# Second attention of a four-stage kernel: row maxima split from PSUM, turned in 32x32 blocks and sent to the query stack by four transfers a group

## The chip, the cores and the metric

The kernel runs on one core of a Trainium2 chip. The metric is the device time of one execution in microseconds (us), median of the runs shown. All data fit in the core's SBUF; the matrix engine (PE), the vector engine (DVE), the scalar engine (ACT), GpSimd (POOL) and the queue of SyncE (SP) work side by side and meet through semaphores, on which an instruction waits (`wait_ge`) before it starts. Each engine runs its instructions in program order.

## The reference

A chain of four blocks on an image batch of 2 x 32 x 32 tokens with 128 channels: L0 (neighbourhood attention), L1 (depthwise 3x3 convolution), L2 (full attention) and L3 (Fourier mixing, Galerkin attention, MLP). The change touches L2 alone:

```
q = _to_heads(_conv1x1(x, Wq, bq), N_HEADS)        # 8 heads of 16 channels
k = _to_heads(_conv1x1(xp, Wk, bk), N_HEADS)       # xp: x with a reflected border of 3
v = _to_heads(_conv1x1(xp, Wv, bv), N_HEADS)
energy = jnp.einsum('bhdq,bhdk->bhqk', q, k)
attn = jax.nn.softmax(energy, axis=-1)
out = jnp.einsum('bhdk,bhqk->bhdq', v, attn)
return gamma * out + x
```

The softmax needs the largest score of each query and head. The kernel computes the scores twice: once to find the maxima, once transposed, with the maximum subtracted inside the product, to take the exponentials.

## The kernel before

**Stacks.** For each of four blocks b (2 images x 2 groups of four heads) a stack of 128 partitions holds queries and keys: `stack(b)[rows, 0, pr, :]` the queries and `[rows, 1, pr, :]` the keys, where pr is a pair of heads and each head e of a pair has a half of 64 partitions. A number is split into a high and a low part, so that products of rounded parts (fp32r) keep the precision; three parts of 16 channels fill 48 partitions of a half. Partitions 48 and 49 carry the negated maximum (high and low) on the query side and ones on the key side. `stkr` is the tile of blocks 0 to 2, `stk3r` of block 3. Block 0 is written by ACT and DVE; for blocks 1 to 3, POOL writes ones and zeros (`blank`), splits the projected values into `nhi` and `nlo` (`natural`), and SP copies them into the stack with 24 transfers of 64 KB each (L527).

**Groups and periods.** There are 16 groups m (block, pair, half of the queries: `phase(m)`) of 8 periods each, 128 periods r in all (`PERIODS`). In a period PE issues, in this order (loop over q at the end of the PE program, where p = q - AHEAD): one second product S(2p), the two first products F(r) with r = q, the second product S(2p+1), and four value products V of period p-2 (shown as 8 matmuls, in tiles of 32 columns). So the second products of a group stand AHEAD = 12 periods behind its first products. S and F are the matmuls `ps<-stkr`, V is `ps<-r_p,r_v`.

**Who does what.** F(r) fills one of two slots of PSUM (two banks each); DVE takes the maxima out of it (L1488, one 128x1024 reduction a period, into `mx`). S fills one of three banks; ACT takes the exponential (L1333). V adds into bank 7, which ACT empties once a group (L1337).

**Maxima of a group.** After the eighth reduction, `maxima(m)` on DVE combines the halves into `ps` (L1464) and writes the negated maximum as high and low part (L1470, L1472) into `zmax`, which is zero elsewhere. The slot of the group's last first product is free when L1472 has ended. Two periods later PE turns `zmax` with four transposes (`l2_turn`, L821) into a PSUM slot, and DVE adds the slot into the group's query stack (L1494). The first S of the group waits for that addition. The order of all this is made by `l2_order()`: ("first", r), ("max", m) one period and a bit behind the group's end, and other work of `L2_JOBS` at given periods, among it the projections "nproj" for blocks 2 and 3 at periods 44 and 60, and "values" of image 1 at 47. All but the loose ones take their turn in the two slots (`slot_free`).

Of the kernel before, what the change touches and what calls it, by code (L numbers as in the profile page):

```python
# [25 lines left out]
C = 128  # L26
# [3 lines left out]
TILE = 512  # L30
# [8 lines left out]
PARTS = 3 * HD  # L39
# [145 lines left out]
AHEAD = 12  # L185
# [3 lines left out]
           44: (("nproj", 2, 0), ("nproj", 2, 1)), 47: (("values", 1, 0), ("values", 1, 1)), 60: (("nproj", 3, 0), ("nproj", 3, 1))}  # L189
# [8 lines left out]
def l2_order():  # L198

    order, ends = [], []  # L200
    for r in range(PERIODS + 2):
        if r < PERIODS:
            order.append(("first", r, 0))
        if r % 8 == 1 and r > 8:
            order.append(("max", r // 8 - 1, 0))
        order += L2_JOBS.get(r, ())
        ends.append(len(order))
    slot, done, freed, at, c, p, f = [], [], [], {}, -1, 0, 0
    for kind, i, k in order:
        loose = kind in LOOSE or (kind, i) in (("values", 0), ("nproj", 1))  # L210
        c += not (loose or k)
        p += kind in ("first", "max")
        f += kind == "max" or kind == "first" and i % 8 < 7
        slot.append(-1 if loose else slot[at[kind, i, 0]] if k else c)
        done.append(p)
        freed.append(f)
        at[kind, i, k] = len(slot) - 1
    return order, slot, done, freed, at, ends
# [15 lines left out]
def build(nc, io):  # L234
# [4 lines left out]
    with ctx:  # L239
# [242 lines left out]
        order, slot, taken, freed, at, ends = l2_order()  # L482
# [10 lines left out]
        def _(sp):  # L493
# [22 lines left out]

            for b in range(1, NB):
                sp.wait_ge(sem("nlo"), b)
                sp.wait_ge(sem("blank"), 4 if b == 1 else 12)
                for head in range(HG):  # L520
                    pr, e = head // 2, head % 2
                    for a in range(2):
                        rows = slice(64 * a + HD * head, 64 * a + HD * (head + 1))
                        for r in range(3):
                            src = (nlo if r == 2 - a else nhi)[rows, :].bitcast(F32)
                            dst = stack(b)[64 * e + HD * r:64 * e + HD * (r + 1), a, pr, :]
                            sp.dma_start(dst.bitcast(F32), src).then_inc(sem(f"stk2_{b}"), 16)  # L527
# [9 lines left out]
        def _(pe):  # L537
# [252 lines left out]
            def slot_free(c):  # L790
# [4 lines left out]
                if kind == "first" and i % 8 == 7:  # L795
                    pe.wait_ge(sem("zmax"), i // 8 + 1)
                elif kind in ("first", "max"):
                    pe.wait_ge(sem("p1"), freed[e])
# [5 lines left out]
            def l2_first(r, bank):  # L804
# [6 lines left out]
                q0 = qh * TILE + 128 * qt  # L811
                for e in (1, 0):
                    rows = slice(64 * e, 64 * e + PARTS)
                    last = mm(ps[:, bank + e, :], stack(b)[rows, 0, pr, q0:q0 + 128], stack(b)[rows, 1, pr, tile(kh)])
                last.then_inc(sem("s1_2"), 1)

            def l2_turn(m, bank):
                pe.wait_ge(sem("zmax"), m + 1)
                for qt in range(4):
                    o = TILE * (m % 2) + C * qt  # L820
                    last = nc.tensor.transpose(ps[:, bank, C * qt:C * (qt + 1)], zmax[:, o:o + C], ident)  # L821
                last.then_inc(sem("s1_2"), 1)

            def l2_entry(e):
# [6 lines left out]
                elif kind == "max":  # L831
                    l2_turn(i, bank)
# [27 lines left out]
            def l2_second(u):  # L860
                m, c, e = u // 16, u // 2 % 8, u % 2
                b, pr, qh = phase(m)
                if u % 16 == 0:
                    pe.wait_ge(sem("p1"), freed[at["max", m, 0]])
# [9 lines left out]
                rows = slice(64 * e, 64 * e + PARTS + 2)  # L874
# [19 lines left out]
            for q in range(PERIODS + AHEAD + 2):  # L894
# [10 lines left out]
                if q < PERIODS + 2:  # L905
                    for e in range(first + 1 if q < PERIODS else ends[q - 1], ends[q]):
# [548 lines left out]
        def _(dve):  # L1455
            v = nc.vector

            def maxima(m, bank):
                w = ps[:, bank, 0:8]
                half = slice(TILE * (m % 2), TILE * (m % 2 + 1))  # L1460
                z, zr = (a[:, half].rearrange("p (g x) -> p g x", x=64) for a in (zmax, zmaxr))
                dve.wait_ge(sem("p1"), freed[at["first", 8 * m + 7, 0]])
                dve.wait_ge(sem("p8"), m + 1)
                v.tensor_reduce(w, mx[:, 16 * (m % 2):16 * (m % 2) + 16].rearrange("p (k g) -> p g k", k=2), AXIS.X, ALU.max).then_inc(sem("m16"), 1)  # L1464
                dve.wait_ge(sem("m16"), m + 1)
                if m > 1:
# [15 lines left out]
            def l2_entry(e):  # L1482
# [8 lines left out]
                elif kind == "max":  # L1491
# [299 lines left out]
        def _(pool):  # L1791
# [298 lines left out]
```

## Time and profile before

| what | value |
|---|---|
| time, median of 3 runs | 524.76 us (523.55 to 525.94) |
| span of the profiled execution | 522.8 us; its own time is not listed apart, the median is 1.96 us above its span |
| second attention in that span | first products from about 150 to 344 us, last value product at 359 us |
| busy in the whole span | PE 494 us (94%), DVE 383 (73%), ACT 349 (67%), POOL 117 (22%) |
| granted clock of PE | 0.99 on average, 0.50 in a stretch near 180 us |

A row of a timeline gives the start and the length of one instruction, or of several equal ones that follow each other (x8), and in brackets how long the engine sat idle before it and who released it. The chain is the work that ended last, followed back. PE's rows count a matmul as busy until its modelled end, so a PE that is busy all the time may still have small waits hidden in longer rows.

### The profile page before, as it was taken

How to read it: one execution, taken by the hardware profiler on the slowest of the kernel's cores; microseconds unless marked ns; L12 is line 12 of the kernel's file. 1: busy time of each engine (PE TensorE's matmuls, PEld its weight loads, DVE VectorE, ACT ScalarE, POOL GpSimd, SP SyncE). 2: the span in 40 equal slices, each digit the busy share in tenths (PEclk: the TensorE clock that was granted, in tenths of full speed). 3: DMA queues.
4: the chain of work that ended last, by engine and by line, in shares of the span. 5: the costliest groups of instructions: out<-in, count | busy, mean ns of one | idle time of the engine just before them, and what ended most of it. 6: DMA issues, size and time to landing. Idle time of an engine off the chain costs nothing.

```text
span 522.8 us, 10651 instructions
## 1 busy us (share of the span) xinstructions
PE 493.7 (94%) x4142; PEld 274.3 (52%) x4142; DVE 383.4 (73%) x739; ACT 348.8 (67%) x671; POOL 116.6 (22%) x110
## 2 busy tenths in 40 slices
PE   5899999999998999999999999999979999799997
PEld 2676676665443343343333334335565486655785
DVE  2566766557767899969799999988437646948996
ACT  2788888988444678768688887784747535437452
POOL 4010000122599797040203000014190000000000
PEclk9999999999999799999999999999999999989999
DMA  8900000000003400024250000004000000000011
GB/s 285 408 7 2 1 3 1 2 2 3 0 0 54 69 1 2 1 40 84 35 87 2 1 2 2 1 1 181 31 4 0 2 1 1 0 0 2 1 41 40
DMA packets 5522, 18.31 MB, mean 35 GB/s; under 512 B 1632, under 2 KB 1760, under 8 KB 5088
## 3 DMA queue, kind: packets, MB, share of 16 engines
q1 hardware_dynamic: 5472, 17.63, 11.9%
q8 instruction: 33, 0.54, 0.4%
q14 instruction: 17, 0.14, 0.1%
HBM read 11.86 MB, written 1.05 MB: 25 GB/s over the span
## 4 chain that ended last, share of the span: by engine, by line
PE 79%; DVE 7%; ACT 6%; POOL 4%; issue 3%; DMA 1%; SPq 0%; ACTq 0%; POOLq 0%; DVEq 0%
PE ps L471 70%; PE ps L631 7%; PE ps L821 2%; POOL stk3r L1843 1%; DVE mx L1488 1%; POOL stkr L1843 1%; ACT r_p L1147 1%; ACT r_p L1149 1%; POOL r_o L1823 1%; DVE r_p L1699 1%; DVE hidlo L1782 1%; ACT r_p L1333 1%; DMA xt<-in_xT 1%; DVE r_prt L1703 1%; ACT r_p L1183 1%
## 5 line engine op out<-in xcount | busy, mean ns | idle before, releaser
L1488 DVE TENSOR_REDUCE mx<-ps 128x2 f32<-128x1024 f32 x128 | 155.1, 1222 | 18.0 <-PE ps L471 16.8
L1333 ACT ACTIVATE r_p<-ps 128x512 f32<-128x512 f32 x256 | 140.1, 598 | 40.3 <-PE ps L471 37.3
L471 PE MATMUL ps<-r_p,r_v 128*32 128x256 f32 (+3 forms) x1344 | 95.2, 369 | 0.7 <-ACT r_o L1337 0.4
L471 PE MATMUL ps<-stkr 50*128 50x512 f32 (+1 forms) x384 | 86.4, 461 | 2.4 <-DVE mx L1488 1.1
L1569 DVE CUSTOM_DVE_ANT_0 r_p<-ps,r_tab 128x209 f32<-128x209 f32 (+1 forms) x128 | 45.0, 401 | 31.6 <-PE ps L471 31.6
L471 PEld LDWEIGHTS ps<-stkr 48*128 48x128 f32 (+1 forms) x384 | 35.7, 188 | 52.0 <-ACT r_p L1333 25.0
L1175 ACT ACTIVATE r_p<-r_p,mx 128x209 f32<-128x209 f32 (+1 forms) x128 | 57.5, 486 | 6.9 <-DVE mx L1569 6.5
L471 PEld LDWEIGHTS ps<-r_p,r_v 128*32 128x32 f32 (+3 forms) x1344 | 28.2, 109 | 50.2 <-ACT r_p L1333 23.4
L631 PEld LDWEIGHTS ps<-cst,r_p 128*95 128x95 f32 (+2 forms) x320 | 35.9, 148 | 17.7 <-issue 8.5
L631 PE MATMUL ps<-cst,r_p 128*95 128x128 f32 (+2 forms) x320 | 43.8, 276 | 1.5 <-ACT r_p L1183 1.0
L1183 ACT ACTIVATE r_p<-ps 95x512 f32<-95x512 f32 (+2 forms) x48 | 28.3, 589 | 9.0 <-PE ps L631 8.7
L1451 ACT ACTIVATE r_stk<-ps,vec 128x512 f32<-128x512 f32 x32 | 21.6, 690 | 18.8 <-PE ps L471 18.0
L471 PE MATMUL ps<-stk3r 50*128 50x512 f32 (+1 forms) x128 | 30.4, 459 | 0.0
L1577 DVE COPY r_p<-ps 95x512 f32<-95x512 f32 (+1 forms) x32 | 22.0, 686 | 10.9 <-PE ps L631 10.9
L1823 POOL TENSOR_TENSOR r_o<-r_o,r_stk 128x512 f32<-128x512 f32 x8 | 10.1, 1275 | 77.9 <-ACT r_stk L1241 77.9
L471 PE MATMUL ps<-xt,w 128*128 128x512 f32 (+1 forms) x40 | 19.6, 673 | 4.4 <-DMA xt<-in_xT 4.4
L1927 POOL TENSOR_TENSOR r_o<-r_o,r_stk 128x512 f32<-128x512 f32 x6 | 7.7, 1286 | 72.0 <-DVE r_stk L1512 72.0
L471 PE MATMUL ps<-r_stk 16*128 16x266 f32 (+1 forms) x256 | 21.9, 411 | 1.7 <-ACT r_stk L1165 1.7
L1782 DVE TENSOR_TENSOR hidlo<-r_stk,hidhi 128x512 fp32r<-128x512 f32 x32 | 22.2, 692 | 1.1
L471 PE MATMUL ps<-cst,r_stk 128*32 128x64 f32 (+5 forms) x392 | 19.3, 256 | 3.1 <-issue 3.1
L471 PE MATMUL ps<-r_o,cst 64*128 64x256 f32 (+1 forms) x88 | 19.7, 445 | 0.2 <-ACT r_o L1195 0.2
L471 PEld LDWEIGHTS ps<-cst,r_stk 128*32 128x32 f32 (+3 forms) x392 | 17.2, 128 | 5.0 <-issue 4.0
(211 smaller groups left out, 781.6 us busy)
## 6 DMA issues: line engine op xcount, KB each, us to landing
r_tab<-in_tab SPq DMA_DIRECT2D x4, 836.0 KB, 13.4
r_tab<-in_w SPq DMA_DIRECT2D x1, 2688.0 KB, 10.1
stkr<-nhi SPq DMA_DIRECT2D x32, 64.0 KB, 2.4
cst<-in_cst SPq DMA_DIRECT2D x1, 1252.5 KB, 18.3
r_tab<-in_tab SPq DMA_DIRECT2D x2, 532.0 KB, 7.2
r_tab<-in_tab SPq DMA_DIRECT2D x1, 1064.0 KB, 9.9
xt<-in_xT SPq DMA_DIRECT2D x4, 256.0 KB, 6.9
stkr<-nlo SPq DMA_DIRECT2D x16, 64.0 KB, 2.4
```

The costliest lines, as they stand in the source:

```text
L471: return nc.tensor.matmul(out, lhsT, rhs, start=start, stop=stop, **kw)
L631: last = nc.tensor.transpose(ps[0:n, 4 + kb % 2, C * h:C * (h + 1)], score[:, u % 2, h, o:o + n], ident)
L821: last = nc.tensor.transpose(ps[:, bank, C * qt:C * (qt + 1)], zmax[:, o:o + C], ident)
L1175: nc.scalar.activation(score[:, u % 2, h, 0:n], score[:, u % 2, h, 0:n], ACT.Exp, bias=mx[:, HG * (u % 2) + h:HG * (u % 2) + h + 1], scale ...
L1183: nc.scalar.activation(pt[0:n, 3 * (u % 2) + kb, :], ps[0:n, 4, :], ACT.Copy).then_inc(sem("ptA"), 1)
L1333: nc.scalar.activation(pa2[:, u % 12, :], ps[:, l2_bank(u), :], ACT.Exp).then_inc(sem("exp2"), 1)
L1451: nc.scalar.activation(hidraw[:, cnt % GRING, :], ps[:, cnt % 6, :], ACT.Gelu, bias=vv(f"bup{cnt % FF}")).then_inc(sem("gelu"), 1)
L1488: v.tensor_reduce(mx[:, o:o + 2], ps[:, bank:bank + 2, :], AXIS.X, ALU.max).then_inc(sem("p1" if i % 8 < 7 else "p8"), 1)
L1569: v.tensor_tensor_reduce(score[:, u % 2, h, 0:n], ps[:, h, 0:n], table(rb, half, HG * g + h), -1.0, 3.0e38, ALU.add, ALU.min, mx[:, i:i + ...
L1577: v.tensor_copy(pt[0:n, 3 * (u % 2) + 1, :], ps[0:n, 5, :]).then_inc(sem("ptD"), 1)
L1782: v.tensor_tensor(hidlo[:, s, :], hidraw[:, g, :], hidhi[:, s, :].bitcast(F32), ALU.subtract).then_inc(sem("hidlo"), 1)
L1823: g.tensor_tensor(og(i), og(i), rec(i), ALU.mult).then_inc(sem("og0"), 1)
```

## The change

- `maxima(m)` writes the two parts densely into a small tile `split_max` (8 numbers x 2) and then one 32x32 block transpose (L1474 of the changed kernel) writes `turned_max`: 4 partitions (head e, part) in each block of 32 hold the maxima as rows. The semaphore `turned` tells SP.
- SP sends each group's maxima with four transfers of 4 x 4 x 32 numbers (2 KB in pieces of 128 bytes) to partitions 16, 40, 64 and 88 of the query stack (`max_rows`), and `rows_in` tells PE. The first S of the group waits for `rows_in`.
- PE's four transposes a group, the slot that they took, and DVE's addition L1494 are gone; so is the clearing of `zmax`.
- The parts of a half lie at partitions 0, 17, 41 (e = 0) and 1, 25, 41 (e = 1), between the rows of the maxima; F and S read 57 partitions instead of 48 and 50. `blank` clears all 128 partitions, with 2 instructions a block instead of 4.
- SP's 24 copies a block are cut into stretches (`between`), with the four transfers of a group behind a given copy.
- AHEAD is 13 instead of 12, and "nproj" of block 2 stands at period 40 instead of 44.

```diff
-AHEAD = 12
+AHEAD = 13
...
-           44: (("nproj", 2, 0), ("nproj", 2, 1)), 47: (("values", 1, 0), ("values", 1, 1)), 60: (("nproj", 3, 0), ("nproj", 3, 1))}
+           40: (("nproj", 2, 0), ("nproj", 2, 1)), 47: (("values", 1, 0), ("values", 1, 1)), 60: (("nproj", 3, 0), ("nproj", 3, 1))}
...
+            def max_rows(m):
+                b, pr, qh = phase(m)
+                if m:
+                    sp.wait_ge(sem("rows_in"), 64 * m)
+                sp.wait_ge(sem("turned"), m + 1)
+                for k in range(4):
+                    sp.dma_start(stack(b)[MAX_AT, 0, pr, tile(qh)].bitcast(F32).rearrange("r (q b i) -> r q b i", q=4, b=4)[:, :, k, :],
+                                 turned_max[32 * k:32 * k + 4, m % 2, :].rearrange("r (q i) -> r q i", q=4)).then_inc(sem("rows_in"), 16)
+
+            between = {(1, 6): 0, (1, 24): 1, (2, 8): 5, (2, 19): 6, (3, 10): 8, (3, 22): 9}
...
+                            copies += 1
+                            if (b, copies) in between:
+                                max_rows(between[b, copies])
+                for m in ((2, 3, 4), (7,), range(10, PH))[b - 1]:
+                    max_rows(m)
...
-            def l2_turn(m, bank):
-                pe.wait_ge(sem("zmax"), m + 1)
-                for qt in range(4):
-                    o = TILE * (m % 2) + C * qt
-                    last = nc.tensor.transpose(ps[:, bank, C * qt:C * (qt + 1)], zmax[:, o:o + C], ident)
...
-                    pe.wait_ge(sem("p1"), freed[at["max", m, 0]])
+                    pe.wait_ge(sem("rows_in"), 64 * (m + 1))
...
-                v.tensor_scalar(zr[:, :, PARTS], w, -1.0, None, ALU.mult).then_inc(sem("zhi"), 1)
...
-                v.scalar_tensor_tensor(zr[:, :, PARTS + 1], w, -1.0, z[:, :, PARTS], ALU.mult, ALU.subtract).then_inc(sem("zmax"), 1)
+                if m:
+                    dve.wait_ge(sem("turned"), m)
+                v.tensor_scalar(split_max[:, :, 0], w, -1.0, None, ALU.mult).then_inc(sem("zhi"), 1)
+                dve.wait_ge(sem("zhi"), m + 1)
+                v.scalar_tensor_tensor(split_max[:, :, 1], w, -1.0, split_max[:, :, 0].bitcast(F32), ALU.mult, ALU.subtract).then_inc(sem("p1"), 1)
+                dve.wait_ge(sem("p1"), 8 * m + 8)
                 if m > 1:
+                    dve.wait_ge(sem("rows_in"), 64 * (m - 1))
+                v.transpose(turned_max[:, m % 2, :].rearrange("p (q x) -> p q x", q=4),
+                            split_max[:, :, :].bitcast(F32).rearrange("p (q e) a -> p q (e a)", q=4).unsqueeze(2).to_broadcast([C, 4, 8, 4])).then_inc(sem("turned"), 1)
...
-                elif kind == "max":
-                    b, pr, qh = phase(i)
-                    dve.wait_ge(sem("s1_2"), taken[e])
-                    v.tensor_tensor(stack(b)[:, 0, pr, tile(qh)], ps[:, bank, :], stack(b)[:, 0, pr, tile(qh)].bitcast(F32), ALU.add).then_inc(sem("p1"), 1)
...
-                    for rows in (slice(32, 64), slice(96, 128)):
...
-                        g.memset(stack(b)[rows, a, :, :].bitcast(F32), float(a)).then_inc(sem("blank"), 1)
...
+                    g.memset(stack(b)[:, a, :, :].bitcast(F32), float(a)).then_inc(sem("blank"), 1)
```

DVE's program around the end of group 2, before; `mx<-ps` is the reduction of a period, `zmaxr` the tile `zmax`:

```order
L1488 TENSOR_REDUCE mx<-ps 128x2 [waits s1_2] x6
L1464 TENSOR_REDUCE ps<-mx 128x8 [waits p8,p1]
L1470 TENSOR_SCALAR zmaxr<-ps 128x8 [waits s1_2,m16]
L1472 SCALAR_TENSOR_TENSOR zmaxr<-ps,zmaxr 128x8 [waits zhi]
L1488 TENSOR_REDUCE mx<-ps 128x2 [waits s1_2] x2
L1494 TENSOR_TENSOR stkr<-ps,stkr 128x512 [waits s1_2]
```

The same place in the changed kernel; `r_tab` is where `turned_max` lies:

```order
L1491 TENSOR_REDUCE mx<-ps 128x2 [waits s1_2] x8
L1464 TENSOR_REDUCE ps<-mx 128x8 [waits p8,p1]
L1468 TENSOR_SCALAR split_maxr<-ps 128x8 [waits turned,m16]
L1470 SCALAR_TENSOR_TENSOR split_maxr<-ps,split_maxr 128x8 [waits zhi]
L1474 STREAM_TRANSPOSE r_tab<-split_maxr 128x128 [waits rows_in,p1]
```

The 128x512 addition two reductions later is gone; a 128x128 block transpose stands right behind L1470, ahead of the next reduction, and waits for it.

PE's program one period behind the end of group 3, before; `32x256` are the value products, the F behind the zmax wait is F(33):

```order
L471 MATMUL ps<-stkr 128x512 [waits zmax]
L471 MATMUL ps<-stkr 128x512
L471 MATMUL ps<-stkr 128x512 [waits exp2]
L471 MATMUL ps<-r_p,r_v 32x256 [waits exp2]
L471 MATMUL ps<-r_p,r_v 32x256 x3
L821 MATMUL ps<-cst,zmaxr 128x128 [waits zmax,p1]
L821 MATMUL ps<-cst,zmaxr 128x128 x3
L471 MATMUL ps<-stkr 128x512 [waits exp2]
```

The changed kernel, at the first S of a group:

```order
L468 MATMUL ps<-r_p,r_v 32x256 x3
L468 MATMUL ps<-stkr 128x512 [waits exp2,rows_in]
L468 MATMUL ps<-stkr 128x512 [waits p1]
L468 MATMUL ps<-stkr 128x512
L468 MATMUL ps<-stkr 128x512 [waits exp2]
L468 MATMUL ps<-r_p,r_v 32x256 [waits exp2]
```

No transposes stand between the value products and the next S any more; the wait for the maxima is on `rows_in`, and behind it on PE stand the next F, S and V.

SP's program for block 2 in the changed kernel (before, the 24 copies followed each other with no wait between them):

```order
L535 DMA stkr<-nhi 16x1024 [waits blank,nlo]
L535 DMA stkr<-nhi 16x1024
L535 DMA stkr<-nlo 16x1024
L535 DMA stkr<-nhi 16x1024
L535 DMA stkr<-nlo 16x1024
L535 DMA stkr<-nhi 16x1024 x3
L520 DMA stkr<-r_tab 4x4x32 [waits turned,rows_in]
L520 DMA stkr<-r_tab 4x4x32 x3
L535 DMA stkr<-nlo 16x1024
```

The transfers of a group's maxima wait in the queue for `turned`, and the copies behind them wait with them.

## Rows read from the trace of the kernel before

**Rows 1.** The page, part 4: share of the chain by engine, by line.

```profile
PE 79%; DVE 7%; ACT 6%; POOL 4%; issue 3%; DMA 1%; SPq 0%; ACTq 0%; POOLq 0%; DVEq 0%
PE ps L471 70%; PE ps L631 7%; PE ps L821 2%; POOL stk3r L1843 1%; DVE mx L1488 1%; POOL stkr L1843 1%; ACT r_p L1147 1%; ACT r_p L1149 1%; POOL r_o L1823 1%; DVE r_p L1699 1%; DVE hidlo L1782 1%; ACT r_p L1333 1%; DMA xt<-in_xT 1%; DVE r_prt L1703 1%; ACT r_p L1183 1%
```

**Rows 2.** The chain, 255 to 350 us: start, length, what.

```profile
269.43 10.65 PE ps L471 x95
280.08 0.59 PE ps L821 x4
```

**Rows 3.** Timeline, 198 to 218 us: start, length, engine, line, operation, count, idle before.

```profile
207.60 0.64 PE L471 MATMUL ps<-r_p,r_v 128*32 128x256 f32 x8
207.71 6.21 DVE L1488 TENSOR_REDUCE mx<-ps 128x2 f32<-128x1024 f32 x5 [0.24 <-PE ps L471]
...
211.92 0.74 PE L471 MATMUL ps<-stkr 50*128 50x512 f32 x4
...
213.83 0.64 PE L471 MATMUL ps<-r_p,r_v 128*32 128x256 f32 x8
...
214.44 0.17 DVE L1472 SCALAR_TENSOR_TENSOR zmaxr<-ps,zmaxr 128x8 fp32r<-128x8 f32 x1
214.53 2.35 DVE L1488 TENSOR_REDUCE mx<-ps 128x2 f32<-128x1024 f32 x2
...
215.33 0.64 PE L471 MATMUL ps<-r_p,r_v 128*32 128x256 f32 x8
...
216.79 0.68 DVE L1494 TENSOR_TENSOR stkr<-ps,stkr 128x512 fp32r<-128x512 f32 x1
...
217.60 0.64 PE L471 MATMUL ps<-r_p,r_v 128*32 128x256 f32 x8
```

**Rows 4.** Timeline, 140 to 180 us, the start of the second products.

```profile
171.22 5.74 DVE L1488 TENSOR_REDUCE mx<-ps 128x2 f32<-128x1024 f32 x5
...
172.48 0.93 PE L471 MATMUL ps<-stkr 50*128 50x512 f32 x5 [0.92 <-DVE mx L1488]
```

**Rows 5.** Groups of VectorE by form, 150 to 370 us: busy, mean ns, idle before.

```profile
L1512 DVE STREAM_TRANSPOSE r_stk<-r_stk 128x512 f32<-128x512 f32 x7 | 5.0, 712 | 0.2
...
L1512 DVE STREAM_TRANSPOSE r_stk<-r_stk 128x256 f32<-128x256 f32 x2 | 0.9, 446 | 0.1
```

**Rows 6.** Timeline, 140 to 180 us, POOL, PE and SP's queue.

```profile
148.72 7.38 POOL L1843 MEMSET stk3r<- 32x2048 f32 x4
...
158.74 1.96 PE L471 MATMUL ps<-x,cst 128*128 128x512 f32 x4 [0.65 <-POOL x L1900]
...
159.65 2.35 POOL L1877 TENSOR_TENSOR nlo<-r_prt,nhi 128x1024 fp32r<-128x1024 f32 x1
...
162.03 1.22 SPq L527 DMA_DIRECT2D stkr<-nhi  x2
...
163.29 0.59 SPq L527 DMA_DIRECT2D stkr<-nlo  x1
```

**Rows 7.** Transfers that write stkr, SP's queue: last line, issue to landing.

```profile
DMA to landing us min/median/max: 2.2/2.4/3.6
```

**Rows 8.** Timeline, 345 to 372 us, after the last first product.

```profile
345.95 0.17 DVE L1472 SCALAR_TENSOR_TENSOR zmaxr<-ps,zmaxr 128x8 fp32r<-128x8 f32 x1
...
349.60 0.51 PE L471 MATMUL ps<-stk3r 50*128 50x512 f32 x2
...
350.61 0.50 PE L471 MATMUL ps<-stk3r 50*128 50x512 f32 x2
```

**Rows 9.** Stretches: us, busy of PE, PEld, DVE, ACT, POOL; clock, DMA share, GB/s.

```profile
171.00:174.00 3.00, 1.87 (x10) 0.89 (x9) 3.00 (x4) 2.69 (x4) 0.29 (x1) 1.00 0.62 104
174.00:183.00 9.00, 9.00 (x54) 3.36 (x53) 7.13 (x9) 5.66 (x11) 8.49 (x6) 0.62 0.31 53
```

**Rows 10.** Timelines, 190 to 250 and 216 to 234 us: POOL, PE.

```profile
203.91 2.37 POOL L1897 TENSOR_TENSOR x<-x,r_tab 128x1024 f32<-128x1024 f32 x1
...
220.64 1.98 PE L471 MATMUL ps<-x,w 128*128 128x512 f32 x4
```

More of the change, by code:

```diff
@@ L38 @@
 NEG = -float(2 ** 100)
-PARTS = 3 * HD
+PART_AT = ((0, 17, 41), (1, 25, 41))
+STACKED = 57
+MAX_AT = slice(16, 89, 24)
 NPAIR = NH // 2
@@ L200, in l2_order @@
     order, ends = [], []
[L201 to L205, printed above, removed]
+    for r in range(PERIODS):
+        order.append(("first", r, 0))
         order += L2_JOBS.get(r, ())
         ends.append(len(order))
-    slot, done, freed, at, c, p, f = [], [], [], {}, -1, 0, 0
+    slot, done, at, c, p = [], [], {}, -1, 0
     for kind, i, k in order:
@@ L211, in l2_order @@
         c += not (loose or k)
-        p += kind in ("first", "max")
-        f += kind == "max" or kind == "first" and i % 8 < 7
+        p += kind == "first"
         slot.append(-1 if loose else slot[at[kind, i, 0]] if k else c)
         done.append(p)
-        freed.append(f)
         at[kind, i, k] = len(slot) - 1
-    return order, slot, done, freed, at, ends
+    return order, slot, done, at, ends
 W3 = [("wq3", C), ("wk3", C), ("wv3", C), ("wo3", C), ("lkg", C), ("lkb", C), ("aw1", 2048), ("aw2", 512),
@@ L481, in build @@
         DEN, BC, HB, CEN, VAR = {20: 0, 22: 1, 24: 2, 26: 3}, {21: 0, 23: 1, 31: 2, 33: 3}, {25: 0, 28: 1}, {27: 0, 30: 1}, {29: 0, 32: 1}
-        order, slot, taken, freed, at, ends = l2_order()
+        order, slot, taken, at, ends = l2_order()
         conv_end = len(PE_TAPS) - 1
@@ L794, in slot_free @@
                 kind, i, k = order[e]
[L795 to L798, printed above, removed]
+                if kind == "first":
+                    pe.wait_ge(sem("p1"), taken[e])
                 elif kind == "nproj":
@@ L873, in l2_second @@
                     pe.wait_ge(sem("exp2"), u - 2)
-                rows = slice(64 * e, 64 * e + PARTS + 2)
+                rows = slice(64 * e, 64 * e + STACKED)
                 mm(ps[:, l2_bank(u), :], stack(b)[rows, 1, pr, 128 * c:128 * c + 128],
@@ L904, in _ @@
                     l2_values(p - 2)
-                if q < PERIODS + 2:
-                    for e in range(first + 1 if q < PERIODS else ends[q - 1], ends[q]):
+                if q < PERIODS:
+                    for e in range(first + 1, ends[q]):
                         l2_entry(e)
@@ L1459, in maxima @@
                 w = ps[:, bank, 0:8]
-                half = slice(TILE * (m % 2), TILE * (m % 2 + 1))
-                z, zr = (a[:, half].rearrange("p (g x) -> p g x", x=64) for a in (zmax, zmaxr))
-                dve.wait_ge(sem("p1"), freed[at["first", 8 * m + 7, 0]])
+                dve.wait_ge(sem("p1"), 8 * m + 7)
                 dve.wait_ge(sem("p8"), m + 1)
@@ L1992, in triple @@
         out = np.zeros((w.shape[0], NPAIR, 2, 64), f)
-        for r in range(3):
-            out[..., HD * r:HD * (r + 1)] = w.reshape(w.shape[0], NPAIR, 2, HD)
+        for e in range(2):
+            for o in PART_AT[e]:
+                out[:, :, e, o:o + HD] = w.reshape(w.shape[0], NPAIR, 2, HD)[:, :, e]
         return out.reshape(w.shape[0], -1)
@@ L2020, in pack @@
         one = np.zeros((C, 1), f)
-        one[[48, 49, 112, 113]] = j
+        one[MAX_AT] = j
         low_ = np.zeros((C, 1), f)
         for e in range(2):
-            low_[64 * e + HD * part:64 * e + HD * (part + 1)] = 1.0
+            low_[64 * e + PART_AT[e][part]:64 * e + PART_AT[e][part] + HD] = 1.0
         v["ls_" + w_[1]] = low_
```

32 lines of the change are left out of this document (13 added, 19 removed).

## The prediction, made before the changed kernel was run

> **What bounds the kernel now.** I read the chain of waits first. It is PE's for 79% of the span, and 2% of the span are the transposes of L821 [rows 1]. In the quiet part of the second attention (groups 8 to 14) the chain stays on PE and repeats itself: 10.65 us of products and 0.59 us of transposes, 11.24 us a group [rows 2]. The timeline of one such group, read from one value product V to the next, shows what the 11.24 us are made of [rows 3]. From 207.60 to 213.83 lie five undisturbed periods of 1.246 us, with ACT's emptying of bank 7 in one of them; I take 1.24 for a period. The sixth takes 1.50 (213.83 to 215.33), the seventh 2.27 (215.33 to 217.60), the eighth again 1.24. A group is thus 8 x 1.24 = 9.92, 0.03 for bank 7, and 1.29 lost at its seam: 0.26 in the sixth period and 1.03 in the seventh.
>
> The reader should see what those two are. In the sixth, F(8m+9) wants the slot of F(8m+7), whose bank holds the maxima until L1472 has ended (214.44 + 0.17 = 214.61). In the seventh stand the four transposes (0.59), and 0.44 of waiting for slots: DVE starts its next reduction only at 214.53, and the turn has taken one of the two slots.
>
> DVE looks like a second bound, with reductions 1.24 us apart (6.21 / 5, [rows 3]). It is not: where it has a backlog five of them take 5.74 us, so one can start every 1.13 us ((5.74 - 1.22) / 4, 1.22 being the length of one; [rows 4]). In the quiet part it waits for PE, and a period is PE's own length.
>
> **The change part by part.** A group's end is the period of F(8m+7); in rows 3 it begins at 211.92.
>
> *PE's transposes* go: 0.59 us a group, on the path [rows 2].
>
> *L1494 on DVE* goes, 0.68 us at 216.79 [rows 3]. *A block transpose* comes, of 128 columns. The nearest rows are 712 ns for 512 columns and 446 ns for 256 [rows 5]: 266 ns for 256 more, so 0.31 us for 128 (bounds: 0.18, were only the fixed part left, and 0.45, were 128 no shorter than 256). It waits for L1472: 214.61, some 0.04 for the semaphore, 214.65 to 214.96. The next reduction starts 0.08 before its predecessor's end, as at 214.53: at 214.88 instead of 214.53, and ends at 216.10.
>
> *What is left of the seam.* F(8m+9) still waits 0.26 for L1472. The next F would stand at about 215.95 (a V at 215.33, 0.57 to the next S, a little more) and needs the slot that the reduction until 216.10 frees: 0.15 us (0 with the shortest transpose, 0.3 with the longest). The reduction after that starts at 216.01, and its slot is asked for a full period later: no wait. So the seam falls from 1.29 to 0.41 and a group from 11.24 to 10.36, a gain of 0.88. DVE then needs some 10.1 us a group (seven steps of 1.13, one of 1.22, and 0.95 from the last reduction's end to the next start, 213.93 to 214.88): it fits, with 0.3 to spare.
>
> *The way by SP* replaces the way by PE. SP takes up a semaphore in 0.03 us (nlo ends at 162.00, the first copy starts at 162.03) and issues a copy every 0.63 us (two from 162.03 to 163.29) [rows 6]. A copy lands 2.4 us after its issue, 2.2 at least, 3.6 at most [rows 7]. No row shows a 4x4x32 transfer; the copies of 64 KB are the nearest, and I take their median and keep 2.2 and 3.6 as ends. Maxima turned at 214.96 are then in at 214.96 + 0.03 + 3 x 0.63 + 2.4 = 219.28. The first S of the group stands six periods behind the group's end (13 - 7): 211.92 + 6 x 1.24 + 0.41 + 0.03 = 219.80. The cover is 0.5 us, 0.7 at a landing of 2.2; at 3.6 it is overdrawn by 0.7. Queued behind that S on PE are F, S and V, and on them wait DVE and ACT: what comes late is paid in full, in each group.
>
> The page "DMA: Bandwidth & Descriptors" of the Trainium skill (Specifications) says that transfers below 512 B do not reach the line rate and are read, modified and written; 128-byte pieces would be such. The same page (Anatomy of one DMA) gives a fixed cost of about 2.0 us; with it in place of 2.4 the arrival is, as an estimate, 218.9, and the sum would be lower by 0.4, in the tail alone. No row here has pieces that small.
>
> *SP's queue.* A group's transfers also wait behind copies. Groups 5 and 6: 4 + 11 issues between one `turned` and the next, 9.5 us of 10.36. After group 6's: 4 + 5 issues and a landing, 8.1 us; F(64), which needs them, comes nine periods and a seam after that group's end, 9 x 1.24 + 0.41 - 3.04 (211.92 to 214.96) = 8.5 us after that `turned`. Groups 8 and 9: 4 + 12 issues, 10.1 us of 10.36. Groups 0 and 1: 4 + 18, 13.9 us; the first S of group 1 stands eight periods after the first S of all (172.48, [rows 4]), through the slow stretch below, so at about 172.5 + 9.9 + 3.4 = 185.8, and the rows are in at about 184. It fits everywhere, by 0.3 at the narrowest; a copy held up there costs once.
>
> *AHEAD 13 and "nproj" at 40.* "nproj" of block 2 needs POOL's convolution, which ends at 206.28; it stood at 220.64 [rows 10] and moves ahead by four periods and the gains so far, to about 212: no wait. One period more ahead means one more with F alone at the start and one more with S and V alone at the end, where a period lasts 1.01 us (349.60 to 350.61, [rows 8]).
>
> *The tail.* In the last group the cover is short. L1472 starts at 345.95, so turned at 345.95 + 0.17 + 0.04 + 0.31 = 346.47, in at 350.8. The first S of that group was at 349.60 [rows 8]; without the turn (0.59) and one period later it would be at 350.0. It waits until 350.8, and the end moves by +1.2 us against the last F (+1.0 with a landing of 2.2, +2.4 with 3.6).
>
> *The start.* POOL clears a block with two instructions for four: 3.7 of the 7.38 us at 148.72 go, and POOL's next addition is what PE waits for at 158.74, 0.65 us [rows 6]: -0.6 (0 to -0.65). The two seams of groups 0 and 1 lie where DVE has a backlog and the clock is low; I give them 0.6 together (0 to 2 x 0.88).
>
> *57 partitions* instead of 48 or 50: nothing, since the products stream the same 512 columns.
>
> **The sum.** Thirteen seams (groups 2 to 14) x 0.88 = -11.4, the start -1.2, the tail +1.2: -11.4. The profiled span becomes 522.8 - 11.4 = 511.4. The median stands 1.96 above that span, and I carry the same difference: 524.76 - 11.4 = **513.4 us**.
>
> **The rivals.** 0.5% (2.6 us) is about what a measurement of this kernel can tell from no change.
>
> (B) *The rows come late in every group.* For it: a cover of 0.5 us, no row of such a transfer, landings up to 3.6. Against it: the median of 2.4, and 2 KB are less to move than 64. With 3.6, fifteen groups lose 0.7 each: 513.4 + 10.5 = 523.9. With half of that, 518.7. The kernel is slower by over 0.5% (527.4) once each is 0.93 late: from a landing of 3.8 us, or an issue of 1.1 us in place of 0.63. The page's rule on small pieces would act at this place.
>
> (C) *DVE binds, and taking work off PE gives little.* If a reduction takes 1.25 from start to start, DVE needs 8 x 1.25 + 0.95 = 10.95 a group: a gain of 0.29, thirteen times, so 524.76 - 3.8 = 521.0 with start and tail cancelling. For it: the spacing of 1.24 in rows 3. Against it: 1.13 in rows 4.
>
> (D) *The clock.* From 174 to 183 PE was granted 0.62 on average, so the low one of its two levels for 6.8 of 9 us, after a stretch in which it was busy 1.87 of 3 us [rows 9]; that cost some 3.4 us. PE pauses no less there after the change, and I keep the stretch. Without it the time would be 510, unless group 1's rows then come late; with one more elsewhere, 517.
>
> **How the numbers follow.** Forecast (511 to 516) 0.63. B 0.18: below 522 in 0.11, even in 0.04, slower in 0.03. C 0.08, half of it faster by over 0.5%, half even. D 0.09, either way faster. A misreading of the seam that makes it slower, 0.02. Faster 0.63 + 0.11 + 0.04 + 0.09 = 0.87, same 0.04 + 0.04 = 0.08, slower 0.05. The range from 509.5 to 520 leaves out C, the worse half of B and the misreading, under 0.2.
>
> **What would show it.** Right: a group in the quiet part of 10.3 to 10.5 us, with one period of about 1.5 and one of about 1.4; a block transpose of 0.31 us; reductions 1.13 apart behind the seam and 1.24 later; SP's four issues 0.63 apart, landing within 2.4; PE waiting for SP's transfers in the last group alone. Wrong: PE waits for them in most groups, the four take longer to issue than copies do, or reductions stay 1.24 apart right behind the seam.

## The result, and the profile after

The changed kernel takes 510.95 us (median of 4 runs, 510.73 to 511.05); the kernel before, with one more run on the same chip, 525.3 us (523.55 to 525.94). The ratio is 0.970, with a 95% interval from 0.964 to 0.976. The forecast was 513.4 us, range 509.5 to 520. Ratios and medians leave out runs that are over 1.5% slower than the fastest of their kernel; three of the ten of e1, below, are such.

The page of the changed kernel gives the span, the busy time of the engines, the granted clock in 40 slices, and the shares of the chain by engine and by line:

```profile
span 509.1 us, 10593 instructions
PE 481.4 (95%) x4078; PEld 268.6 (53%) x4078; DVE 375.4 (74%) x739; ACT 347.4 (68%) x671; POOL 106.1 (21%) x103
PEclk9999999999999789999999999999999999699999
PE 61%; DVE 27%; ACT 6%; issue 3%; DMA 1%; POOL 0%; SPq 0%; DVEq 0%; ACTq 0%; POOLq 0%
```

Before, the chain was PE's for 79% and DVE's for 7% [rows 1]. Now a quarter of it lies on DVE, although DVE is busy for 8 us less. The chain through two seams of the quiet part shows how (start, length, what):

```profile
260.77 0.31 DVE r_tab L1474
261.08 6.85 DVE mx L1491 x6
267.94 1.23 DVE mx L1491
...
270.50 0.19 DVE ps L1464
...
270.91 0.18 DVE split_maxr L1470
...
271.11 0.31 DVE r_tab L1474
271.42 6.85 DVE mx L1491 x6
```

From block transpose to block transpose it is 10.34 us (271.11 - 260.77), where rows 2 had 11.24. The timeline of PE at that seam (V are the rows `r_p,r_v`, as in [rows 3]):

```profile
269.12 0.64 PE L468 MATMUL ps<-r_p,r_v 128*32 128x256 f32 x8
269.69 0.73 PE L468 MATMUL ps<-stkr 57*128 57x512 f32 x4
270.35 0.64 PE L468 MATMUL ps<-r_p,r_v 128*32 128x256 f32 x8
270.92 0.94 PE L468 MATMUL ps<-stkr 57*128 57x512 f32 x4
271.79 0.64 PE L468 MATMUL ps<-r_p,r_v 128*32 128x256 f32 x8
272.36 0.96 PE L468 MATMUL ps<-stkr 57*128 57x512 f32 x4
273.25 0.64 PE L468 MATMUL ps<-r_p,r_v 128*32 128x256 f32 x8
```

Two periods are longer than the rest, 1.44 (270.35 to 271.79) and 1.46 (to 273.25), against 1.23 ahead of them (269.12 to 270.35). The waits hide in matmul rows of 0.94 and 0.96 instead of 0.73. The seam thus loses 0.21 and 0.23 us, where it lost 1.29 [rows 3].

**Where the 13.7 us of the span went.** The stretches are read from the start of L1464 of a group (its maxima; the line moves by a few in some experiments) to that of another, and to the end of the last V. The third row is the changed kernel run again, later and on another chip (the experiment e11); experiments follow. A chip's own reference matters: the same kernel had 510.95 on one and 512.71 on another.

| kernel | up to group 0 | groups 0 to 2 | 2 to 15 | 15 to last V | rest | span | median |
|---|---|---|---|---|---|---|---|
| before | 165.47 | 26.08 | 153.97 | 13.89 | 163.39 | 522.8 | 525.3 |
| changed | 164.29 | 25.88 | 142.38 | 14.61 | 161.94 | 509.1 | 510.95 |
| e11 changed, again | 166.07 | 24.73 | 142.40 | 14.61 | 163.39 | 511.2 | 512.71 |
| e1 AHEAD 12 | 166.75 | 25.60 | 146.26 | 19.54 | 161.45 | 519.6 | 517.41 |
| e2 nproj at 44 | 165.47 | 25.89 | 144.10 | 14.60 | 159.94 | 510.0 | 513.63 |
| e3 transposes on PE | 165.00 | 26.62 | 144.41 | 15.54 | 161.53 | 513.1 | 517.5 |
| e4 block transpose twice | 165.27 | 24.96 | 145.00 | 14.78 | 162.99 | 513.0 | 515.53 |
| e5 late turn | 165.27 | 25.97 | 147.58 | 14.61 | 163.37 | 516.8 | 516.25 |
| e6 late turn, AHEAD 14 | 165.06 | 25.54 | 142.14 | 15.63 | 163.63 | 512.0 | 515.62 |
| e7 AHEAD 14 | 165.21 | 25.45 | 142.32 | 15.61 | 161.61 | 510.2 | 512.56 |
| e8 variance later | 166.28 | 24.58 | 142.39 | 14.63 | 163.72 | 511.6 | 512.32 |
| e9 clearing in four | 166.29 | 26.12 | 142.38 | 14.59 | 161.32 | 510.7 | 512.6 |
| e10 turn behind, AHEAD 14 | 165.66 | 25.49 | 139.96 | 15.58 | 163.31 | 510.0 | 511.8 |
| e12 split by reductions | 164.55 | 24.44 | 137.78 | 15.59 | 160.84 | 503.2 | 509.43 |

The column "2 to 15" is the instrument: where nothing in it was touched (changed, e8, e9, e11) it reads 142.38 to 142.40. The rest, whose code is the same in all, scatters from 159.9 to 163.7, the stretch up to group 0 by 2.5, and groups 0 to 2 by 2.2: a time apart by less than some 3 us is read from the columns, not from the medians. The rest goes largely with the granted clock of PE in it: from 430 to 470 us that was 0.96 in e2, e3 and e12 (rest 159.9, 161.5 and 160.8) and 0.83 in e8 and e10 (163.7 and 163.3). What decides it there, no run shows. Between the first two rows 11.59 of the 13.70 us come from groups 2 to 15, 0.2 from groups 0 to 2, -0.72 from the tail. The 1.18 up to group 0, the 0.2 and the 1.45 of the rest are no larger than that scatter.

### The profile page after: what moved, and what is told of

Same layout as the page of the kernel before. It is cut to its first block, busy times and chain, and to the rows that moved or that the text cites. A ratio compares the mean times of both kernels' runs of the same rounds, so it can differ in the third digit from the quotient of the medians.

```text
span 509.1 us, 10593 instructions
## 1 busy us (share of the span) xinstructions
PE 481.4 (95%) x4078; PEld 268.6 (53%) x4078; DVE 375.4 (74%) x739; ACT 347.4 (68%) x671; POOL 106.1 (21%) x103
## 3 DMA queue, kind: packets, MB, share of 16 engines
HBM read 11.86 MB, written 1.05 MB: 25 GB/s over the span
## 4 chain that ended last, share of the span: by engine, by line
PE 61%; DVE 27%; ACT 6%; issue 3%; DMA 1%; POOL 0%; SPq 0%; DVEq 0%; ACTq 0%; POOLq 0%
PE ps L468 52%; DVE mx L1491 21%; PE ps L644 7%; ACT r_p L1149 1%; ACT r_p L1151 1%; DVE hidlo L1781 1%; DVE r_tab L1474 1%; ACT r_p L1335 1%; DMA xt<-in_xT 1%; ACT r_p L1185 1%; DVE r_p L1698 0%; DVE ps L1464 0%; DVE r_prt L1702 0%; POOL x L1898 0%; DVE split_maxr L1468 0%
## 5 line engine op out<-in xcount | busy, mean ns | idle before, releaser
L1491 DVE TENSOR_REDUCE mx<-ps 128x2 f32<-128x1024 f32 x128 | 151.6, 1214 | 13.5 <-PE ps L468 13.1
L1335 ACT ACTIVATE r_p<-ps 128x512 f32<-128x512 f32 x256 | 138.6, 598 | 28.8 <-PE ps L468 21.5
L468 PE MATMUL ps<-stkr 57*128 57x512 f32 x384 | 84.0, 460 | 2.4 <-ACT r_prt L1313 0.9
L468 PEld LDWEIGHTS ps<-stkr 57*128 57x128 f32 x384 | 35.6, 189 | 53.7 <-ACT r_p L1335 33.8
L468 PE MATMUL ps<-stk3r 57*128 57x512 f32 x128 | 30.2, 454 | 0.2 <-DMA stk3r<-r_tab 0.2
L468 PEld LDWEIGHTS ps<-stk3r 57*128 57x128 f32 x128 | 12.5, 184 | 13.7 <-ACT r_p L1335 9.9
```

The lines of the kernel that those rows point to most:

```text
L468: return nc.tensor.matmul(out, lhsT, rhs, start=start, stop=stop, **kw)
L1335: nc.scalar.activation(pa2[:, u % 12, :], ps[:, l2_bank(u), :], ACT.Exp).then_inc(sem("exp2"), 1)
L1491: v.tensor_reduce(mx[:, o:o + 2], ps[:, bank:bank + 2, :], AXIS.X, ALU.max).then_inc(sem("p1" if i % 8 < 7 else "p8"), 1)
```

## The experiments

Edits are against the changed kernel. The runs e1 to e4 share one chip (before there 524.43 us), e5 to e8 another (526.86), e9 to e12 a third (523.86).

**e3: the four transposes put back on PE**, reading the identity and writing a bank of the second products, so that neither a slot nor L1494 comes back with them.

```diff
+                if u % 16 == 8:
+                    for qt in range(4):
+                        nc.tensor.transpose(ps[:, l2_bank(u), C * qt:C * (qt + 1)], ident, ident)
```

> The changed kernel, and in the middle of each group four transposes of the identity on PE, written into a bank that the next second product overwrites (the length of the removed ones, 0.59 us together, with no wait and no slot). Theory, PE sets the quiet period: each group pays 0.59, 16 of them 9 to 10 us: 519 to 521, groups of 10.9 us. Rival, DVE sets the period and PE has room: under 2 us more, 511 to 513, groups of 10.4.

Measured: ratio 0.985 (0.981 to 0.990) to before, groups of 10.49 us. The theory missed: 0.59 us of PE's work cost 0.15 a group, nearer to the rival's 10.4. PE's timeline at the seam of that run:

```profile
272.90 0.64 PE L468 MATMUL ps<-r_p,r_v 128*32 128x256 f32 x8
273.47 0.66 PE L878 MATMUL ps<-cst 128*128 128x128 f32 x4
274.06 0.73 PE L468 MATMUL ps<-stkr 57*128 57x512 f32 x4
274.72 0.64 PE L468 MATMUL ps<-r_p,r_v 128*32 128x256 f32 x8
275.29 0.73 PE L468 MATMUL ps<-stkr 57*128 57x512 f32 x4
```

The long rows of 0.94 and 0.96 are gone: all products take 0.73 again. The middle of a group's second products is, thirteen periods on, the period of F(8m+9): the transposes stand just where PE would wait for DVE, and take the place of the 0.44 of waiting: 10.34 + 0.59 - 0.44 = 10.49. So in the changed kernel the seam is DVE's, and PE has room there. The time says less: the profiled run, 514.91, is 4.0 above that of the changed kernel, 2.0 of it in groups 2 to 15; the other three runs, at a lower mean clock (0.974 to 0.980 for 0.987), take 517.4 to 518.5.

**e4: the block transpose done twice**, the second into spare columns.

```diff
+                v.transpose(r_tab[:, W3N + 2304:W3N + 2432].rearrange("p (q x) -> p q x", q=4),
+                            split_max[:, :, :].bitcast(F32)...to_broadcast([C, 4, 8, 4]))
```

> The changed kernel with the block transpose issued twice, the first time into an unused place (0.31 us more of DVE in each group, at the seam). Theory: DVE's stretch without reductions at the seam is paid on PE beyond what two slots of PSUM hide, so 0.25 to 0.31 in each of some fourteen groups: 514.5 to 515.5, groups of 10.6 us. Rival, DVE has some 0.3 us a group to spare and swallows it: 511 to 511.5, groups of 10.35 to 10.4.

Measured: ratio 0.983 (0.978 to 0.988), quiet groups of 10.53 (10.78 in two, in which DVE also stands idle for 0.3 behind L1464; why, the profile does not show). DVE's rows at a seam:

```profile
272.39 0.31 DVE L1474 STREAM_TRANSPOSE r_tab<-split_maxr 128x128 f32<-128x128 f32 x1
272.62 0.27 DVE L1476 STREAM_TRANSPOSE r_tab<-split_maxr 128x128 f32<-128x128 f32 x1
272.82 3.45 DVE L1493 TENSOR_REDUCE mx<-ps 128x2 f32<-128x1024 f32 x3
```

The second delays the next reduction by 0.20 (272.82 instead of 272.62), and the group grows by 0.19. What DVE spends there is paid in full.

**e1 and e7: one period of cover less, and one more** (`AHEAD = 12`, `AHEAD = 14`).

> The changed kernel with AHEAD 12 again, all else as changed. Theory: a group's rows are in some 0.9 us before the first second product that needs them (in the profile of the changed kernel group 10 is turned at 281.77, its fourth transfer starts at 284.01 and lands 1.71 later, at 285.72; that product stands at about 286.6). One period less (1.24) overdraws this by 0.35 to 0.4 in each of some fourteen groups: 516 to 517 us against 510.95, groups of 10.7 us in the quiet part, and PE waits for SP's transfers in most groups. Rival one, the cover is the 0.5 us that was forecast: overdrawn by 0.75, groups of 11.1, 521 us. Rival two, the arrival is hidden with a period to spare: 510 to 511.

> The changed kernel with AHEAD 14 alone. Theory: nothing in the groups, whose rows are in on time already; in the last group the wait of 0.7 us for the rows goes, and a period with S and V alone takes the place of a full one, some 0.9 more: 510.8 to 511.8. Rival, rows are late by a little in each group: 506 to 509.

e1 gave a ratio of 0.988 (0.984 to 0.992), groups of 10.62 to 10.75 and 146.26 in the column. PE now waits for the rows in most groups. The chain at a seam runs from DVE through SP's queue and the transfer to PE, and from PE's products back to DVE:

```profile
285.92 0.32 DVE r_tab L1474
...
286.31 0.71 SPq L520
...
287.80 0.64 SPq L520
...
288.48 1.69 DMA stkr<-r_tab
...
290.20 4.49 PE ps L468 x38
```

Its tail is what the theory had not reckoned with, 19.54 us for 14.61. In the last group PE stands 1.23 us for the rows, and the windows (PE, PEld, DVE, ACT and POOL busy with counts, then granted clock, DMA share, GB/s) show what follows:

```profile
341.00:344.00 3.00, 1.77 (x12) 0.63 (x12) 2.93 (x7) 1.54 (x4) 2.12 (x2) 0.93 0.01 2
...
350.00:353.00 3.00, 3.00 (x20) 0.97 (x20) 1.86 (x5) 1.71 (x4) 0.33 (x1) 0.50 0.02 5
```

After 1.77 busy of 3 us the clock falls to the lower of its two levels (1.2 of 2.4 GHz) for the rest of the attention, and a period there takes 1.73 (V at 344.02 and 345.75) where the tail of before had 1.01 [rows 8]. The ten runs of this kernel lie from 515.5 to 525.3, and the trace is of one of 521.4, so how many of them lost the clock there stays open. The three fastest (515.5 to 516.2) had a mean clock of 0.983, that one 0.970: by estimate (0.013 x 515 us x 2) 13 us less at the low level, about as long as this stretch. They are 5 us faster, near the 516 to 517 of the theory.

e7 left the groups at 10.34 and took PE's last wait for the rows away, against one period more at the end: 15.61 instead of 14.61. Its ratio is 0.978 (0.970 to 0.985). Thirteen is thus the right number for these groups, and the cover is between 0 and one period: e1 is overdrawn by 0.3 to 0.4 of 1.24, so it is about 0.9.

**e2: "nproj" of block 2 at period 44 again.**

```diff
-            40: (("nproj", 2, 0), ("nproj", 2, 1)), ...
+            44: (("nproj", 2, 0), ("nproj", 2, 1)), ...
```

> The changed kernel with the projection of block 2 at period 44 again instead of 40. Theory: SP works in order, so the maxima of group 5 stand behind the first 8 copies of block 2, and these now start four periods (5 us) later, at about 224 instead of 219; the rows of group 5 come some 3 us too late, the copies behind group 6's maxima press on F(64), and the seam of group 4 is no longer hidden under the projection: 513 to 516 us, with one long wait of PE for a transfer near 232. Rival, the place of the projection does not matter, only its work: 510.7 to 511.3.

Measured: ratio 0.980 (0.974 to 0.985), 144.10 in the column, 1.7 more. PE's waits have one row that the changed kernel has not:

```profile
PE ps L468 <- DMA stkr<-r_tab: 1.5, 1, 1.5
```

The chain leads to it from SP's queue: eight copies back to back from 225.51, then the four transfers of group 5, whose block transpose had ended at 226.16.

```profile
229.91 0.59 SPq L535
...
230.61 0.71 SPq L520
...
233.19 1.69 DMA stkr<-r_tab
```

So the job at 40 is part of the change's transfers: at 44 block 2's copies come later, and the rows of group 5 stand behind them, as the theory had it; the wait is 1.5.

**e9: the clearing in four instructions** of 64 partitions (semaphore counts doubled).

```diff
-                    g.memset(stack(b)[:, a, :, :].bitcast(F32), float(a)).then_inc(sem("blank"), 1)
+                    for rows in (slice(0, 64), slice(64, 128)):
...
+                        g.memset(stack(b)[rows, a, :, :].bitcast(F32), float(a)).then_inc(sem("blank"), 1)
```

> The clearing of a stack block goes back to four instructions, each over 64 partitions, as in the kernel before. Theory (the start gains because POOL clears in half the time and PE waits for POOL's next addition): clearing of the first block 7.4 us instead of 3.7, first products 0.5 to 0.65 us later, groups 2 to 15 still 142.4 us, time 0.5 to 0.7 us above the changed kernel of the same call. Rival (the start's gain was scatter): no longer wait on PE, within 0.2 us of it.

> The changed kernel once more, unchanged, so that the other three have it on the same chip. Groups 4 to 15 of 10.34 us, groups 2 to 15 together 142.4 us (start of one maxima to start of the last), time 510 to 512.5 us. The rival, that the scatter between chips lies in the second attention, expects groups of another length.

POOL's timeline in e9:

```profile
149.57 7.37 POOL L1842 MEMSET stk3r<- 64x2048 f32 x4
157.08 2.35 POOL L1899 TENSOR_TENSOR x<-x,xt 128x1024 f32<-128x1024 f32 x1
```

At its place the theory holds: the clearing takes 7.37 us again, PE waits 0.65 for the addition as in [rows 6], and from the preceding products (`r_o,w`) to those that need the addition PE takes 8.07 us, as before, where the changed kernel and e11 take 7.55. In the time, where 0.5 to 0.7 more was expected, it can't be seen: 512.60 against 512.71 for e11, within the scatter.

**e8: the "variance" jobs one period later** (at 10 and 11), to see whether the low clock at the start can be had back.

> The changed kernel with the two variance products of the first block's normalisation at periods 10 and 11 instead of 9 and 10, behind a first product that need not wait. Theory: PE's pause at 165.9 to 167.6 in the profile of the changed kernel is its waiting for DVE's split at the head of its queue, with F(10) behind it; with F(10) ahead the start is up to 1.5 us shorter, and if the pauses no longer drop the granted clock (0.50 from 168 to 171 and again from 175 to 182) up to 3.4 us more: 506.5 to 510.5. Rival, the start is set by ACT's and DVE's chain and the clock drops all the same: 510.5 to 511.5.

Measured: ratio 0.975 (0.969 to 0.981). PE's wait for the split of the queries (L1481) fell from 1.7 to 0.7 us, but the clock is low for 10.3 us as in e11 (1 less the granted clock, summed over windows of 3 us from 160 to 187, times two). Groups 0 to 2 take 24.58, against 24.73 in e11, so the start is no shorter. The rival's mechanism holds; the time, 512.32, is above both ranges, which were set from the 510.95 of another chip.

**e5 and e6: the block transpose behind the next group's first reduction**, and, so that the slot comes free at once, the combined maxima in SBUF instead of the slot; e6 has AHEAD 14 as well.

```diff
-                w = ps[:, bank, 0:8]
+                w = r_tab[:, W3N + 2304 + 8 * (m % 2):W3N + 2312 + 8 * (m % 2)]
...
+                    if i % 8 == 0 and i:
+                        turn_maxima(i // 8 - 1)
```

> The changed kernel with the maxima combined in SBUF instead of PSUM (so the slot of the group's last first product is free when its reduction ends) and the block transpose moved behind the next reduction; AHEAD 13. Theory: the seam (0.43 us a group) falls to 0.1, since DVE's pause is cut in two pieces of 0.65 and 0.3, but the maxima are turned 1.1 us later, more than the cover of 0.9 less the 0.35 won; 0.5 to 0.6 us late in each group, so 510.95 + 14 x 0.2 = 513 to 514, and PE waits for transfers in most groups. Rival, the seam is lost on something else than DVE's pause: groups of 10.35 with the wait on top, 518 or more.

> As the run before, with AHEAD 14. Theory: the period more covers the later turn (0.6 us to spare), so the seam's 0.35 us a group is won: groups of 10.0 us in the quiet part, 14 x 0.35 = 4.9 less, some 0.5 more for the longer tail: 506 to 507. Rival, the seam is not DVE's pause: groups of 10.35, 511 to 512.

Both missed. e5 gave a ratio of 0.982 (0.975 to 0.990), e6 of 0.981 (0.975 to 0.987). The quiet groups did what was expected: 10.29 in e5, whose rows come late by 0.2 to 0.3, and 10.05 in e6. But groups beside POOL's work grew: the one behind group 2, 10.35 in the changed kernel, took 13.56 (e5) and 11.38 (e6). DVE and POOL in e6, at the end of group 3:

```profile
201.98 0.17 DVE L1463 TENSOR_REDUCE r_tab<-mx 128x8 f32<-128x16 f32 x1
202.09 1.13 POOL L1898 TENSOR_SCALAR r_tab<-pad,vec 128x1024 f32<-128x1024 f32 x1
202.18 1.07 DVE L1467 TENSOR_SCALAR split_maxr<-r_tab 128x8 fp32r<-128x8 f32 x1
...
203.28 0.17 DVE L1469 SCALAR_TENSOR_TENSOR split_maxr<-r_tab,split_maxr 128x8 fp32r<-128x8 f32 x1
```

Eight numbers a partition take 1.07 us instead of 0.17, and end as POOL's instruction ends (203.25 and 203.22). In e5 one takes 2.01, and the subtraction, with two operands in SBUF, 1.05. With the maxima in PSUM, as in the changed kernel, all sixteen scalings take 0.166 to 0.168, five of them while POOL works. In e6 these rows are the whole loss: 0.90 more at group 3 makes 10.93 of 10.05, and at group 2 a scaling of 0.61 and a subtraction of 1.05 make 11.38. The Trainium skill ("SBUF — State Buffer", Who interferes with whom) says that a scaling from SBUF to SBUF can use, and an operation with two SBUF inputs does use, ports that DVE shares with GpSimd and that one of the two holds for its whole instruction, and that a reduction never contends there. These rows agree with the first; the second is what e12 tries.

**e10 and e12: the way on.** e10 keeps the maxima in PSUM and moves the transpose alone, with AHEAD 14. e12 has them in SBUF, and makes both parts by reductions:

```diff
+                v.tensor_reduce(split_max[:, :, 0], mx[...], AXIS.X, ALU.max, negate=True).then_inc(sem("zhi"), 1)
                 v.tensor_reduce(w, mx[...], AXIS.X, ALU.max).then_inc(sem("m16"), 1)
...
-                v.tensor_scalar(split_max[:, :, 0], w, -1.0, None, ALU.mult).then_inc(sem("zhi"), 1)
...
-                v.scalar_tensor_tensor(split_max[:, :, 1], w, -1.0, ...).then_inc(sem("p1"), 1)
+                    v.tensor_reduce(split_max[:, :, 1], pairs, AXIS.X, ALU.add, negate=True).then_inc(sem("mlo"), 1)
```

> The block transpose stands behind the next group's first reduction, the maxima stay in PSUM, and AHEAD is 14 so that the rows keep their cover. Theory (of the 0.43 us lost at a seam, 0.22 are the transpose that delays the next reduction, 0.21 the slot that waits for the split): quiet groups 10.1 to 10.15, groups 2 to 15 together 139.3 to 139.9 us, one period more of second products alone at the end (+1.0), so 1.5 to 2.1 us below the changed kernel of the same call. Rival (the slot alone sets the seam): groups of 10.3, and the time 0.5 to 1.1 above it, as with AHEAD 14 alone. No stretched instruction of DVE in either case, since each reads PSUM.

> As the one before, but the maxima go to SBUF and both parts are made by three reductions (high: negated maximum, low: negated sum of the maximum and the high part), so that the slot comes free at the last reduction of the group. Theory (the 0.3 to 2.0 us long scaling and subtraction of the two runs with the maxima in SBUF came from POOL working at the same time, and a reduction is not held up by POOL): every one of the three takes 0.17 to 0.2 us in all 16 groups, quiet groups 10.05, groups 2 to 15 together 138.6 to 139.2 us, 2.2 to 2.9 below the changed kernel of the same call. Rival (anything of DVE from SBUF to SBUF is held up while POOL works): some reductions of 0.3 to 2 us in the groups beside POOL's work, groups 2 to 15 together 141 to 142.5 us, the time within 1 us of the changed kernel.

e10: groups of 10.12, 139.96 in the column (0.06 above what was expected), 2.44 less than e11, and 0.97 more at the tail. Its median is 0.9 us below e11's, less than the 1.5 to 2.1 expected, which the scatter outside the second attention covers. So the transpose ahead of the reduction is the second of the two losses (0.22 a group), as the theory had it.

e12: quiet groups of 9.92 (10.22 in one), which is 8 x 1.24: the seam loses nothing. No reduction is held up by POOL: all 48 take 0.156 to 0.174, those of groups 0 to 3 beside POOL's work (DVE's rows of one seam, then POOL's of the same stretch):

```profile
198.82 0.17 DVE L1466 TENSOR_REDUCE split_maxr<-mx 128x8 fp32r<-128x16 f32 x1
198.91 0.16 DVE L1467 TENSOR_REDUCE split_maxr<-mx 128x8 f32<-128x16 f32 x1
199.11 0.17 DVE L1471 TENSOR_REDUCE split_maxr<-split_maxr 128x8 fp32r<-128x16 f32 x1
...
197.81 1.12 POOL L1900 TENSOR_SCALAR r_tab<-pad,vec 128x1024 f32<-128x1024 f32 x1
199.02 2.38 POOL L1902 TENSOR_TENSOR x<-x,r_tab 128x1024 f32<-128x1024 f32 x1
```

The column falls to 137.78, 4.62 below e11 and 0.8 more than expected, with 0.98 given back at the tail. Its median of 509.43 us is 3.3 below e11 on the same chip, ratio to before 0.971 (0.966 to 0.975) where e11 has 0.978 (0.974 to 0.983). The two intervals overlap, so that e12 beats the changed kernel is shown by the column, and by the medians only likely.

## Why the prediction was right, and where not

The large term held. Thirteen seams gave -11.59 where -11.4 was forecast: a group of 10.34 for 10.36, with losses of 0.21 and 0.23 for 0.26 and 0.15. The block transpose takes 0.311 us for an estimated 0.31. Reductions behind the seam run 1.14 apart (six steps in 6.85), as the backlog of [rows 4] had them, and later 1.23. Rivals B and C did not come: PE waits for the rows once, in the last group, for 0.2 us.

```profile
PE ps L468 <- DVE stkr L1481: 1.7, 1, 1.7
PE ps L468 <- DMA stk3r<-r_tab: 0.2, 1, 0.2
```

What the sum said of the *parts* of a seam needs a correction. It named 0.59 of PE's transposes and 0.44 of waiting for slots beside them. e3 shows that 0.59 of transposes alone, without their slot and L1494, cost 0.15 where DVE sets the seam. They stood one period earlier there than before the change; behind F(8m+9), at their old place, they would cover the second wait alone, so by estimate 0.59 - 0.23 = 0.36. So perhaps 0.15 to 0.36 of the 0.90 gained is PE's work, and the larger part that DVE comes to its next reduction, and that no slot is taken. This is inferred from e3 and e4; the slot and L1494 were not put back by themselves. The step that said of DVE "it fits, with 0.3 to spare" did not hold at the seam: in e4 0.20 more on DVE cost 0.19. What DVE has to spare lies behind the seam and does not pay back a wait at it.

Four terms were mis-sized.

- *The way of the rows.* The tail's chain has it: four issues 0.68 apart (0.64 and a gap of 0.04) for 0.63, landing 1.71 after the last one's start for 2.4.

```profile
333.56 0.64 SPq L520
...
334.92 0.64 SPq L520
335.60 1.71 DMA stk3r<-r_tab
337.35 0.55 PE ps L468 x2
```

  From the first issue to the landing it is 3.75, for 4.29 forecast; the cover is about 0.9, for 0.5. The 64 KB copies were the wrong neighbour of a 2 KB transfer, and even their lowest landing, 2.2, was no lower bound. The Trainium skill ("DMA: Bandwidth & Descriptors", Anatomy of one DMA) has about 2.0 us as the fixed cost, which is nearer; that section is on transfers issued by GpSimd, though, these are issued by SP, and 1.71 is below it. Its rule on pieces below 512 B, weighed in the prediction, did not make these transfers slower than the copies; the same page (Why small descriptors are slow) says that transfers within SBUF don't suffer the penalty of small pieces. The 1.71 against 2.4 does not speak against that, but no run sends the same 2 KB in larger pieces.
- *The tail.* +0.72 for +1.2: the rows came 0.5 earlier.
- *The start.* POOL's clearing gave 0.52, for 0.6. The two seams of groups 0 and 1 were given 0.6; groups 0 to 2 got shorter by 0.2 in the profile of the changed kernel and by 1.35 in e11, which is the same kernel, so the size of this term is not resolved. What the forecast left out, and both profiles show, is that a seam freed on PE moves what is behind it: at group 0's seam PE now waits 1.69 us for DVE's split of the queries (`stkr` L1481), where it waited 0.54 behind the transposes. The work that came next on PE was DVE's to release.
- *The clock.* The low stretch was kept, as forecast, but in this profile it is longer: 10.2 us at the low level instead of 6.8 (worked out as for e8), after 165 to 168 in which PE was busy 1.31 of 3 us. That is not so in every execution: e1, e4 and e12 have 6.8 there, e10 13.6, the others 10.2.

```profile
165.00:168.00 3.00, 1.31 (x5) 0.48 (x4) 3.00 (x4) 1.21 (x1) 1.43 (x1) 0.98 0.40 67
168.00:171.00 3.00, 3.00 (x5) 0.79 (x4) 2.68 (x3) 0.00 (x0) 0.00 (x0) 0.50 0.27 44
...
177.00:180.00 3.00, 3.00 (x20) 0.82 (x20) 2.62 (x6) 1.68 (x3) 2.82 (x3) 0.50 0.60 105
180.00:183.00 3.00, 3.00 (x28) 1.17 (x24) 1.96 (x3) 1.64 (x4) 2.92 (x3) 0.75 0.28 46
```

The forecast called "nproj" at 40 and AHEAD 13 free of waits, and they are. What it did not say is what they carry: at 44 the column grows by 1.7 (e2), at AHEAD 12 by 3.9 and the tail by 4.9 (e1). The 2.45 us between forecast and median come less from these terms, which add up to -0.2 (seams -0.2, clearing +0.1, the first groups with their clock +0.4, tail -0.5) because the last two nearly cancel, than from the stretches that the change does not touch: 0.66 less at the beginning of the kernel and 1.45 less behind the attention, which the scatter of those stretches covers. How near the number came is thus in part luck.

## What to carry to other kernels

When work leaves the engine on the path, ask which engine the next wait is for: here the seam passed from PE to DVE, and from then on 0.2 us on DVE cost 0.2 us a group while 0.59 us on PE, at the place of its waits, cost 0.15. A path through a queue is priced by transfers of its own size, and its cover is measured by moving it one period each way; where it is overdrawn, the pause can cost the clock as well. Times that differ by less than the scatter of untouched stages are told apart by the length of the stage that was touched.

## What the runs showed of the hardware that was not expected

- A transfer of 2 KB in 128-byte pieces within SBUF lands 1.69 to 1.71 us after the start of its issue on SP, one of 64 KB after 2.4.
- In the profile of e1 a pause of 1.23 us was followed by some 13 us at the low clock; the 0.2 us of the changed kernel in the same place was not.
- The same eight numbers a partition take DVE 0.17 us from PSUM, and up to 2.01 us from SBUF while POOL works; three reductions from SBUF to SBUF stay at 0.16 to 0.17.
